# Four chained cross-attention blocks: head scaling and the epsilon add moved from GpSimd to VectorE, with new orders of merging the stages

## The edit

The head scaling (`normal` = `turned` times `rec`) moves from GpSimd to VectorE, right behind the reciprocal; the epsilon add ahead of the reciprocal root moves to VectorE behind `bn_aggr`, and GpSimd keeps the power. All fourteen merge strings are replaced by strings with the same digits in another order, so the order within each stream stays and the interleaving of the streams changes. ScalarE's two waits ahead of the exponentials swap places. The strings of two of the fourteen loop kinds:

```diff
 MERGE = {
 ...
-    "11": "112001100120104110014211212122022011112101202101112120010401112122120102120121120102112010021141"
-           "201210210101022101101024012222001222222022020222022002202222002202022220000220020222202200",
+    "11": "101002111021001010121121411012122120020211011221100012110111204101022121121110002210221120402011"
+           "212100001022110224140111010002102222222222220202222002222022200022222202202020220020022200",
 ...
-    "30": "001101110020011100112101110212111101110210120101212210100212101111010021011002121140101011303201"
-           "01201021100431323212202242020220220222020222002202022022002222020202200200",
+    "30": "000202111031011041102110111121021212101022021110001022110112131011011101100214310120131010011101"
+           "20100110201101212222023402220202022202202022020020222022200220200222200200",
 ...
 }
 # ScalarE, scores
-                    act.wait_ge(*st_filled.past(("scores", b, a, n, e)))
                     if step >= 2:
                         act.wait_ge(*step_done.nth(step - 1))
+                    act.wait_ge(*st_filled.past(("scores", b, a, n, e)))
 # VectorE, heads
                     blocks = turned[:].rearrange("p (n c) -> p n c", c=BLK)
+                    shares = normal[:].rearrange("p (n c) -> p n c", c=BLK)[:, :, odd * HD:(odd + 1) * HD]
                     dve.wait_ge(*sums_kept.past(("sums", b, a, g)))
                     if old:
-                        dve.wait_ge(*pool_step.past(("shares", *old)))
+                        dve.wait_ge(*row_step.past(("shares", *old)))
                     chain(dve.transpose(turned[:], sums[:, g % 2]), ("turned", b, a, g))
-                    dve.reciprocal(rec[:], blocks[:, :, HD]).then_inc(*row_step.mark(("rec", b, a, g)))
+                    chain(dve.reciprocal(rec[:], blocks[:, :, HD]), ("rec", b, a, g))
+                    if old and not odd:
+                        dve.wait_ge(*row_step.past(("oT", old[0], old[1], old[2] // 2)))
+                    share = dve.tensor_tensor(shares, blocks[:, :, 0:HD],
+                                              rec[:].unsqueeze(2).to_broadcast([P, TOK // BLK, HD]), ALU.mult)
+                    share.then_inc(*row_step.mark(("shares", b, a, g)))
                     if odd:
 ...
-                        dve.wait_ge(*pool_step.past(("shares", b, a, g)))
+                        dve.wait_ge(*row_step.past(("shares", b, a, g)))
                         dve.transpose(oT[:, t], normal[:]).then_inc(*row_step.mark(("oT", b, a, t)))
 # VectorE, stats
-                    ins.then_inc(*row_step.mark(("moments", b, tag, half)))
+                    chain(ins, ("moments", b, tag, half))
+                    dve.tensor_scalar(spread_of[:, at], moments[:, at, 1], EPS, None, ALU.add) \
+                        .then_inc(*row_step.mark(("eps", b, tag, half)))
 # GpSimd
-                elif kind == "heads":
 ...
-                    pool.tensor_tensor(shares, blocks[:, :, 0:HD], rec[:].unsqueeze(2).to_broadcast([P, TOK // BLK, HD]), ALU.mult) \
-                        .then_inc(*pool_step.mark(("shares", b, a, g)))
                 elif kind == "stats":
                     tag, half = stage[2:]
                     at = slice(2 * half, 2 * half + 2)
-                    pool.wait_ge(*row_step.past(("moments", b, tag, half)))
-                    pool.tensor_scalar(spread_of[:, at], moments[:, at, 1], EPS, None, ALU.add) \
-                        .then_inc(*pool_step.mark(("eps", b, tag, half)))
-                    pool.wait_ge(*pool_step.past(("eps", b, tag, half)))
+                    pool.wait_ge(*row_step.past(("eps", b, tag, half)))
                     pool.tensor_tensor(rstd[:, at], spread_of[:, at], m_half[:, at], ALU.pow) \
                         .then_inc(*pool_step.mark(("rstd", b, tag, half)))
```

More of the change, by code:

```diff
@@ L333 @@
 MERGE = {
[L334 to L339, removed]
@@ L346 @@
-    "30": "001101110020011100112101110212111101110210120101212210100212101111010021011002121140101011303201"
-           "01201021100431323212202242020220220222020222002202022022002222020202200200",
[L348 to L363, removed]
+    "first": "111111141121151101111511125011241012510111011011001515101151120001105110251000101120110112425022"
+           "222025202522210024015242525525545520520054225022502222045452005220225000254040202",
@@ new lines @@
+    "01": "110112010110112131411012121212124130111141011223221001004211101411121210111111011130012012010102"
+           "122202222022120220102020232222002202020202222022002002200022",
+    "10": "001110110241100012010110110212110122131100113101120112001112310101111010210110022101102112010131"
+           "00210022214122102300202202221020202202202020220220222020220220020202022400",
+    "11": "101002111021001010121121411012122120020211011221100012110111204101022121121110002210221120402011"
+           "212100001022110224140111010002102222222222220202222002222022200022222202202020220020022200",
@@ new lines @@
+    "20": "110102111012010111221222102201212210111221011410110121112221141411001210212241220011022004100424"
+           "21102110211101002410112022222420122200202202202202202220220200220422202222020042220220002",
+    "21": "100110110110210203111011101044112211122132110110111011200410112321212014101121200114313110112201"
+           "20111222022202220020122102002000220202022202002202220002220022200202",
+    "30": "000202111031011041102110111121021212101022021110001022110112131011011101100214310120131010011101"
+           "20100110201101212222023402220202022202202022020020222022200220200222200200",
@@ new lines @@
+    "31": "110210102110411021212221200122110202111423113201110311223312332133310113012432110112101200112001"
+           "000022011022141120022220021204020321223311122001011021222020222022020222020222022200022202202202"
+           "2020020022222020",
+    "40": "420100211010111222212200212020212211313101311213142133101110103131411323210110312114010204121134"
+           "222120022132002020220410022202001210221110220104110114022123002020222220222020222022000222202202"
+           "04000222220022224202023",
@@ new lines @@
+    "41": "122110014111010201011212110001111200410111123121232113101211000111100442121400112011000112031100"
+           "00011002110210212200221202321022202022020202200222200202220022023200022022200",
+    "50": "201011021003041110222120101111211111211211142101110311011210103122021110004121031014011042010202"
+           "1120401011040120102222100201220200222032202202002020220022402022204002220220402422030",
+    "51": "110011011201102000110413111210301112110113400111011100011011412011010030212111010121301041010140"
+           "020313011133310300333303323100333300203303330030333303300000333023330333300",
@@ L364 @@
+    "00": "111112010011012010131113011111411101112121110100111110110111011203332013011011011101332233200303"
+           "100331320033433333030302200330333333040300303330033333303",
+    "last": "011011101101101011111200110101120001101121411010111400121401211010100214011010110101101010101102"
+           "0010022000000004002200000200000",
 }
```

## The program it belongs to

```python
q = (qx @ wq + bq).reshape(B, 512, 16, 16).transpose(0, 2, 1, 3)
k = (kx @ wk + bk).reshape(B, 512, 16, 16).transpose(0, 2, 1, 3)
v = (kx @ wv + bv).reshape(B, 512, 16, 16).transpose(0, 2, 1, 3)
s = einsum('bhqd,bhkd->bhqk', q, k) * scale      # attention 0: window of 64 with slopes; 2: causal; others: full
a = softmax(s, axis=-1)
o = einsum('bhqk,bhkd->bhqd', a, v).transpose(0, 2, 1, 3).reshape(B, 512, 256)
x = layernorm(x + o @ wo + bo)                   # (x - mean) / sqrt(var + 1e-5) * g + b
...
x = layernorm(x + gelu(x @ w1 + b1) @ w2 + b2)
```

## The kernel as it stood

| | |
|---|---|
| median of 3 runs | 3412.17 us (3409.64 to 3414.5) |
| profiled execution | 3409.64 us, span 3407.8 us |
| granted TensorE clock | 0.994 of full |
| TensorE busy | 3273.4 us, 96% |
| VectorE busy | 2483.6 us, 73% |
| ScalarE busy | 2168.0 us, 64% |
| GpSimd busy | 1842.8 us, 54% |

### One profiled run, no edit

How to read it: one execution, slowest core, us unless ns; L and a number is a source line. 1 busy time by engine, 2 the same in 40 slices (tenths; PEclk the granted TensorE clock), 3 DMA queues, 4 the chain that set the end, 5 groups by cost and what they waited for, 6 DMA issues and landing times.

```text
span 3407.8 us, 57652 instructions
## 1 busy us (share of the span) xinstructions
PE 3273.4 (96%) x20144; PEld 1784.3 (52%) x20436; DVE 2483.6 (73%) x6187; ACT 2168.0 (64%) x2823; POOL 1842.8 (54%) x1833
## 2 busy tenths in 40 slices
PE   7999999999999999999999999999999999999998
PEld 5655545544555655554454565554446456455442
DVE  4866887666886687766788668676688866867667
ACT  3566766666666666666657657666575665766665
POOL 6644655544764565444586456455467545544543
PEclk9999999999999999999999999999999999999999
DMA  7322322223321232221342132222234312212211
GB/s 228 121 63 78 121 71 66 88 69 105 124 86 61 87 122 63 67 90 63 112 135 96 60 99 86 66 68 86 75 123 126 107 63 91 79 57 72 81 62 55
DMA packets 304450, 304.24 MB, mean 89 GB/s; under 512 B 52050, under 2 KB 278226, under 8 KB 302226
## 3 DMA queue, kind: packets, MB, share of 16 engines
q1 hardware_dynamic: 278436, 298.18, 27.5%
q10 hardware_dynamic: 25728, 2.36, 0.6%
HBM read 217.60 MB, written 82.84 MB: 88 GB/s over the span
## 4 chain that ended last, share of the span: by engine, by line
PE 75%; DVE 13%; POOL 3%; ACT 3%; issue 3%; SPq 2%; DMA 2%; POOLq 0%; ACTq 0%; DVEq 0%
PE pv L915 14%; PE st L890 12%; PE mx L867 12%; PE st L564 11%; PE mx L564 11%; PE mx L971 6%; DVE row_max L1149 6%; PE mx L949 3%; PE mx L967 2%; ACT probs L1066 2%; DVE mx L1152 2%; SPq L728 2%; DVE y L1212 1%; PE st L986 1%; DMA rows_of_max_dram<-max_rows 1%
## 5 line engine op out<-in xcount | busy, mean ns | idle before, releaser
L1066 ACT ACTIVATE probs<-st 128x1024 f32<-128x1024 f32 (+1 forms) x1344 | 1264.3, 976 | 673.1 <-PE st L890 396.5
L1149 DVE TENSOR_REDUCE row_max<-mx 128x1 bf16<-128x512 f32 x2048 | 1292.4, 682 | 218.5 <-PE mx L867 164.8
L1251 POOL TENSOR_TENSOR qm<-q_high,own_rows 128x512 bf16<-128x512 bf16 x768 | 790.9, 1042 | 241.8 <-PE mx L867 193.9
L867 PE MATMUL mx<-k_high,qm 128*128 128x512 bf16 (+4 forms) x2780 | 815.6, 343 | 47.7 <-DVE row_max L1152 23.3
L890 PE MATMUL st<-q_packed,k_packed 97*128 97x512 bf16 (+2 forms) x3072 | 806.5, 345 | 34.9 <-ACT probs L1066 16.8
L915 PE MATMUL pv<-probs,va 128*32 128x512 f32 (+2 forms) x6144 | 703.4, 532 | 7.3 <-DVE row_max L1152 2.0
L867 PEld LDWEIGHTS mx<-k_high,qm 128*128 128x128 bf16 x3072 | 267.8, 97 | 683.6 <-DVE row_max L1149 198.4
L1152 DVE CUSTOM_DVE_ANT_0 mx<-mx,tab 128x192 f32<-128x192 f32 (+4 forms) x1024 | 400.2, 442 | 107.4 <-PE mx L867 99.4
L890 PEld LDWEIGHTS st<-q_packed,k_packed 97*128 97x128 bf16 (+1 forms) x3072 | 278.7, 98 | 364.5 <-ACT probs L1066 125.2
L1284 POOL TENSOR_TENSOR normal<-turned,rec 128x256 f32<-128x256 f32 x192 | 119.6, 623 | 284.9 <-DVE rec L1172 283.8
L1268 POOL TENSOR_TENSOR xl<-xT,xh 128x512 fp32r<-128x512 f32 x116 | 148.7, 1283 | 212.8 <-ACT xh L1034 212.8
(11 more groups left out here) (119 smaller groups left out, 4847.9 us busy)
## 6 DMA issues: line engine op xcount, KB each, us to landing
k_packed<-k_parts_dram SPq DMA_DIRECT2D x576, 128.0 KB, 2.7
q_packed<-q_parts_dram SPq DMA_DIRECT2D x576, 128.0 KB, 2.7
q_parts_dram<-q_low SPq DMA_DIRECT2D x96, 256.0 KB, 2.1
k_parts_dram<-k_low SPq DMA_DIRECT2D x96, 256.0 KB, 2.2
raw_w<-squares_dram SPq DMA_DIRECT2D x69, 256.0 KB, 2.9
q_parts_dram<-q_high SPq DMA_DIRECT2D x48, 256.0 KB, 2.1
k_parts_dram<-k_high SPq DMA_DIRECT2D x48, 256.0 KB, 2.1
raw_w<-w_dram SPq DMA_DIRECT2D x48, 256.0 KB, 2.9
```

The costliest lines, as they stand in the source:

```text
L867: mm = pe.matmul(bank[:, 0:k1 - k0], qm[:, h % RING, i * P:(i + 1) * P], high["k"][s][:, t, k0:k1], start=True, stop=True)
L1066: act.activation(dst[:, :, 0:w], held["scores", b, a, n, e][:, :, 0:w], ACT.Exp, scale=ATT_SCALE[a]) \
L1149: ins = dve.tensor_reduce(top, scores, AX_X, ALU.max, negate=True)
L1251: pool.tensor_tensor(qm[:, h % RING], high["q"][s][:, h // HT], own_rows[:, h % HT:h % HT + 1].to_broadcast([P, TOK]), ALU.mult) \
```

## Measured

New time over old: 1.0102, so slower.

| | before | after |
|---|---|---|
| median | 3411.51 us (3409.64 to 3414.5, 4 runs) | 3447.97 us (3444.5 to 3450.5, 4 runs) |
| span of the profiled execution | 3407.8 us | 3442.4 us |
| VectorE busy | 2483.6 us | 2632.1 us |
| GpSimd busy | 1842.8 us | 1701.0 us |

The change made the kernel slower: the ratio is 1.0102, with a 95% interval of 1.009 to 1.0115, about 35 us. The granted clock is 0.994 in both. The two traces have nearly as many TensorE matmul records (20144 and 20149) and lack nearly as many, so they can be set side by side. The records of the weight loads are complete in every trace (20436).

A forecast was written before the change was run, and what follows sets the result against it. The prediction held the kernel bound by TensorE, but not purely (last-ending chain 75% TensorE, 13% VectorE, 3% GpSimd). Its terms, 10 - 20 - 12 = -22 us, gave 3390 us, range 3345 to 3428 us.

The forecast's parts named there:

- VectorE's added work: On VectorE, the moved multiply and epsilon add lengthen its stream, mostly hidden in idle time; charged +10 us.
- GpSimd's freed queue: GpSimd's in-order queue, no longer blocked behind reciprocals, shortens its part of the last-ending chain: a fifth of 102 us, minus 20 us.
- the new orders: New merge orders change where maxima crowd the three PSUM banks: minus 12 us, 4% of 296 us of stalls, least certain term.
- The price of the multiply: On VectorE the 128x256 multiply should cost about its 128x256 add's 419 ns: 192 x 0.42 = +80 us, an estimate.
- The growth of VectorE's stream: VectorE's stream grows by 20 to 40 us with new self-waits, about 1% of its work, the 79.8 us wait being removed.
- Most of that is hidden: VectorE, idle 27% of the span, hides most of its stream's 20 to 40 us growth; 10 us charged.
- strongest counter-case: New orders pack maxima beside VectorE's other work: 296 us of bank stalls grow a tenth, extra work paid fully; about 3440 us.
- the bank stalls grow by a tenth: Part of the counter-case: the 296 us that TensorE's weight loads stand behind VectorE's row maxima grow by a tenth.

## Afterwards

### Why the prediction was wrong

The prediction was 3390 us, a gain of 22 us, made of +10 us for VectorE's added work, -20 us for GpSimd's freed queue and -12 us for the new orders. The kernel became about 35 us slower, 3447.97 us against 3411.51 us.

**Main cause.** The head multiply on VectorE, which delays the row maxima that free TensorE's PSUM banks. With the whole change but the multiply left out, the kernel took 3417.24 us, 1.0010 of the time before. So 0.92 of the 1.02 points of loss, 31 us, go with the multiply. Half of them, 0.46 points or 16 us (give or take 7 us), are not its work but its stretching: with an operation of the same size that reads only one SBUF tensor the kernel took 3430.22 us (1.0056), and all 192 took 419 to 423 ns, where the multiplies took 426 ns in the median, 635 in the mean and up to 2384. Each of the 57 stretched ones began while GpSimd was computing and ended 0.28 to 0.29 us after GpSimd's operation. The other half is the plain 81 us and the self-wait behind the reciprocal. TensorE's weight loads show the path: they waited 303.3 us behind row maxima with the multiply, 282.9 us with the unstretched operation and 267.3 us with neither, steps of 20 and 16 us beside 16 and 16 us of the time. What the same multiply cost in its old place on GpSimd is not known: no run leaves it out of the kernel before. So the 31 us are its price on VectorE against having no multiply, with the new strings.

The Trainium skill, page "SBUF — State Buffer", section "Who interferes with whom", says that a VectorE instruction with two SBUF inputs contends with a GpSimd instruction that reads SBUF, and that one with at most one SBUF input, outside the two-port modes, does not. The trace agrees on both sides: 40.3 us of stretch in the first form, none in the second. Reading one SBUF tensor was not enough in every form, though: the scaling of `y` reads one and took up to 2237 ns, with a median of 407 ns, in the kernel after. No run here isolates why.

**The price of the multiply was the first step that failed.** The prediction took it from an add of the same shape at 419 ns, 80 us in all. That add reads one input from PSUM and stays at 421 ns after; the multiply reads both from SBUF. Its undisturbed price was right (426 ns), but it took 122 us and not 80. The trace before gave a warning that was not used: VectorE's scaling of `y`, 128x256 from SBUF to SBUF, has a spread that the add lacks:

```profile
L1212 DVE TENSOR_SCALAR y<-y,moments,rstd x288: 332/408/2241, 110.3 to 3403.4; 128x256 f32<-128x256 f32 x144
```

**The growth of VectorE's stream was mis-sized.** The "20 to 40 us" of the prediction took the 79.8 us wait for GpSimd's result off the 80 us of work. VectorE's busy time grew by 148.5 us; less the wait, that is 69 us. The wait was also not free time to be swapped for work: it had stood at 96 transposes, the work stands at all 192 multiplies.

**"Most of that is hidden" was too kind.** The prediction charged 10 us for VectorE's added work. VectorE's idle 27% is an average. Its row maxima free the three PSUM banks from which TensorE takes the next, and its order is fixed, so what stands ahead of a maximum is paid in part: about 16 us for 81 us of plain work, and about 16 us for 41 us of stretching. The trace after shows VectorE's share of the chain that ended last at 22%, from 13% before.

**The freed GpSimd queue did not give its 20 us.** The prediction took off a fifth of the 102 us that GpSimd had in the chain that ended last. GpSimd's work did shrink by 142 us, and its 283.8 us wait for reciprocals went. But its wait for TensorE ahead of the masks rose from 193.9 to 424.4 us, and its wait for moments (337.1 us) became one of 484.4 us for the epsilon add. Weight loads waited 26.9 us for masks before and 28.6 us after: the masks had hardly been late. The 3% of the chain that was GpSimd's was no measure of what a shorter queue would give. What it gives depends on the strings: with the old ones, moving the work off GpSimd took the kernel from 3412.26 to 3473.91 us; with the new ones, from 3511.97 to 3441.58 us. There GpSimd's multiply had been late: VectorE had waited 133.5 us for it.

**The new orders could not be priced alone.** With the old strings and the moved work the kernel took 3473.91 us (1.0181); with the new strings and the old placement 3511.97 us (1.0282); with both, and ScalarE's waits as before, 3441.58 us (1.0086). So the strings save about 32 us where the work is moved and cost about 96 us where it is not. A reason for the latter is seen in its trace, which was followed at one place: the multiply queued behind 2.1 us remainders on GpSimd, VectorE stood 133.5 us for it instead of 79.8 us, once 5.24 us, with TensorE idle 4.11 us behind that and at half its clock for the 5 us after. By the mean granted clocks, time lost to the lower level is at most (1 - 0.984) x 3511 = 56 us there, (1 - 0.990) x 3478 = 35 us with the moved work under the old strings, and (1 - 0.994) x 3408 = 20 us before; an estimate, since it counts TensorE as the limit throughout. So up to 36 of the 96 us, and up to 15 of the 62 us, are clock. The term of -12 us against the kernel before has no counterpart: with new strings and no multiply at all the kernel only equals the one before, although its weight loads wait 28 us less behind row maxima (267.3 us against 295.7 us). Where those 28 us went is not traced.

**What the prediction named and had right.** Its strongest counter-case was that bank stalls grow and the extra VectorE work is paid, with 3440 us; the end lies 8 us beyond, outside the range up to 3428 us. That it came so near is in part luck. Its own terms, 30 us of stalls and 20 to 40 us of work paid in full, make 3462 to 3482 us; the work proved larger and was paid in part, and the stretching was not in it. That the bank stalls grow by a tenth holds weakly: weight loads behind row maxima 303.3 us after against 295.7 us, 3% more, and the matmuls' own wait 44.5 us against 27.8 us.

**Left open.** Why the moved work costs about twice as much under the old strings is traced only in part: to the clock, to more stretching of VectorE's other operations (the epsilon adds 35.7 us against 25.4 us, the scaling of `y` 157.2 us against 145.8 us) and to weight loads that waited 49.5 us behind that scaling, against 29.0 us. That loss was not split between the multiply and the epsilon add either. The swapped ScalarE waits (3441.58 us without the swap, 3447.97 us with it, intervals overlapping) and the epsilon add (3442.61 us with it on GpSimd) may carry about 5 and 3 us by the ratios, and up to 12 and 10 us by the intervals; neither is resolved.

### What to carry to other kernels

Before an elementwise operation goes from GpSimd to VectorE, look at where its inputs are: with both in SBUF it waited here for nearly whole GpSimd operations, so price it by the GpSimd operations running there, not by a neighbour that reads PSUM, and compare the mean with the median in the trace. The idle share of an engine that runs in fixed order and frees another's banks cannot be counted as room for more work; here about a fifth of the plain work ahead of the releasing operations was paid. Orders of work and placement of work belong together: each was tried alone here and was worse than the two together, so neither can be credited by itself.

### What the runs showed of the hardware that was not expected

One VectorE multiply of 426 ns took 2384 ns when it began 0.04 us behind a GpSimd subtraction of 2.15 us; over 192 of them the stretch came to 40.3 us with GpSimd busy 49% of the span. All 57 stretched ones ended 277 to 286 ns after the GpSimd operation that they had met; six that began in its last 0.14 us were not stretched. A single TensorE stall of 4.11 us was followed by 5 us at a granted clock of 0.50, the 1.2 GHz level, so a late multiply on GpSimd cost more than the wait that the trace names. It also works the other way, more mildly: the mask that GpSimd began at 971.48 us, while that multiply was ending, took 1.22 us, where masks take 1.04 us. Of 768 masks 20 took over 1.15 us after, one before. A one-input reduction of the same size, at the same 192 places, kept within 419 to 423 ns, though 59 of them also began while GpSimd was computing.
